# Moving the first chunk's preparation and the weight's quantising between the groups of a statistics pass

### What does this kernel compute?

```python
x = L0_attn_u                                   # 32 x 1024 x 512, f32
xn = layernorm(x)                               # mean and variance of each row
# the scan branch, u = xn
delta_r, Bm, Cm = split(xn @ W_x.T, [64, 80])   # 64 | 16 | 16 columns
delta = softplus(delta_r @ W_dt.T + b_dt)
A_bar = exp(delta[..., None] * -exp(log_A))
h[t] = A_bar[t] * h[t-1] + delta * Bm * xn      # along the 1024 rows, 16 states for each of 512 channels
attn = sum_n(h * Cm) + xn * D_param
# the fp8 branch
s = 448 / max|xn| over the WHOLE tensor;  xq = fp8(xn * s) / s
wq = the same for the weight, with its own maximum
out = x + attn + xq @ wq.T + bias
```

### What was edited?

The order of the statistics pass is kept, but after given groups each engine gets pieces of other work (PE_EARLY, ACT_EARLY, DVE_EARLY): the weights' transposes, the weight's maximum, scale and quantising (its two full-width sums go to Pool), the diagonal of D, the first chunk's normalising with a standard deviation from groups 0 to 7, its projection, softplus and delta times x. The global maximum is no longer formed from all rows' standard deviations, but as a maximum of square over variance (ratios), in three parts, after groups 10, 57 and 63; one square root of one column follows. The factor s is then multiplied into B of the first chunk, W_x, the normalising vectors and the first chunk's xnT. The first chunk's decays are computed ahead of the scale; its fp8 power and step and the bias rows move into the first chunk's scans. DVE's folds by scans become plain maximum reductions, one of 3 x 512 elements for a group's squares. The groups from 8 on are read with four neighbouring rows to a partition. The constants are loaded after two groups.

```diff
+PE_EARLY = {4: ["WxT", "WdtT"], 6: ["wmaxT"], 8: ["wmaxB"], 10: ["wT0", "wT1"], 12: ["wT2", "wT3"],
+            17: ["xnT0", "xnT1"], 19: ["xnT2", "xnT3"], 21: ["dbl"], 23: ["BT", "pre0"], 25: ["pre1"],
+            29: ["pre2"], 31: ["pre3"], 38: ["turn0", "turn1"], 40: ["turn2", "turn3"]}
+ACT_EARLY = {2: ["magnitude"], 5: ["WxT", "WdtT"], 11: ["wT0", "wT1"], 12: ["std"], 13: ["wT2", "wT3"],
+             15: ["norm0", "norm1"], 16: ["norm2", "norm3"], 18: ["xnT0", "xnT1"], 20: ["xnT2", "xnT3"],
+             22: ["dbl"], 24: ["BT", "abs0", "exp0"], 25: ["log0"], 26: ["abs1", "exp1"], 27: ["whole0", "log1"],
+             29: ["whole1"], 30: ["abs2", "exp2"], 31: ["log2"], 32: ["abs3", "exp3"], 33: ["whole2", "log3"],
+             35: ["whole3"]}
+DVE_EARLY = {4: ["wmax"], 7: ["wmax_row"], 9: ["w_scale"], 10: ["part_A"], 13: ["rstd"], 14: ["w_power"],
+             15: ["w_step"], 16: ["diagonal"], 26: ["sum0"], 28: ["lost0", "sum1"], 30: ["lost1"],
+             32: ["sum2"], 34: ["lost2", "sum3"], 36: ["lost3"], 39: ["turn0", "turn1"], 41: ["turn2", "turn3"],
+             57: ["part_B"]}
...
-        landing = [work[:, 0], work[:, 1], avals[:, 0], avals[:, 1], h[:, 0]]
-        stats = bT[:, 0].rearrange("p i d -> p (i d)")[:, 0:tiles * 6].rearrange("p (t s) -> p t s", s=6)
+        landing = [avals[:, 0], avals[:, 1], h[:, 0], h[:, 1], h[:, 2]]
...
+                if grp == WEIGHTS_AT:
+                    sp.dma_start(w_in, weight.rearrange("(j p) d -> p j d", p=P)).then_inc(consts_loaded, 16)
+                    sp.dma_start(Wx_in, W_x).then_inc(consts_loaded, 16)
+                    sp.dma_start(Wdt_in, W_dt.rearrange("(c p) r -> p c r", p=P)).then_inc(consts_loaded, 16)
+                    sp.dma_start(Aneg[:, :, :], log_A.rearrange("(c p) n -> p c n", p=P)).then_inc(consts_loaded, 16)
+                    with nc.allow_non_contiguous_dma(reason="two vectors of 512 numbers, a column for each block"):
+                        sp.dma_start(Dcol[:, :], D_param.rearrange("(c p) -> p c", p=P)).then_inc(consts_loaded, 16)
+                    for r in range(2):
+                        sp.dma_start(duT[r:r + 1, 1, 1], bias.rearrange("(o d) -> o d", o=1)).then_inc(consts_loaded, 16)
...
+                if grp in X_LOAD_AT:
+                    K = X_LOAD_AT.index(grp)
+                    sp.dma_start(xt[:, K], x_dram[K]).then_inc(x_loaded[K], 16)
+                if grp >= LANDINGS:
+                    wait(sp, own_done, OWN[grp - LANDINGS + 1])
+                    wait(sp, moments_ready, SC[grp - LANDINGS + 1])
+                source = x_dram if grp < chunks else x_rows
+                sp.dma_start(landing[j], source[grp]).then_inc(stat_x[j], 16)
...
+            pool.wait_ge(w_step_ready, 1)
+            g.tensor_tensor(wTf, wTf, wq[:, :, :], ALU.add).then_inc(w_shifted, 1)
+            pool.wait_ge(w_shifted, 1)
+            g.tensor_tensor(wq[:, :, :], wTf, wq[:, :, :], ALU.subtract).then_inc(wq_ready, 1)
...
+            def moment(b, k):
+                index, tile = SC[b] + k, GROUP - scalars[b] + k
+                if k == 0:
                     act.wait_ge(mean_ready, b + 1)
-                wait(act, squares_used, index - SQ_RING + 1)
-                wait(act, moments_ready, index - SQ_RING + 1)
-                a.activation(squares(index), landing[b % LANDINGS][:, tile], ACT.Square, bias=negmean[:, index:index + 1],
-                             accum_out=stats[:, b * GROUP + tile:b * GROUP + tile + 1, 2]).then_inc(moments_ready, 1)
+                    wait(act, squares_used, b - SQ_GROUPS + 1)
+                a.activation(squares(b)[:, k], landing[b % LANDINGS][:, tile], ACT.Square, bias=negmean[:, index:index + 1],
+                             accum_out=squared[:, index:index + 1]).then_inc(moments_ready, 1)
...
+                for name in ACT_EARLY.get(b, []):
+                    early(name)
             a.preload_act_table(ACT.Sqrt)
-            act.wait_ge(std_asked, 1)
-            a.activation(tmp2, tmp, ACT.Sqrt).then_inc(std_ready, 1)
-            a.activation(root, top_square, ACT.Sqrt).then_inc(std_ready, 1)
+            act.wait_ge(ratio_ready, 1)
+            a.activation(root[:, 0:1], highest[:, 5:6], ACT.Sqrt).then_inc(root_ready, 1)
             a.preload_act_table_set("natural_log_exp_and_others")
-            act.wait_ge(rstd_ready, 1)
-            for i in range(NC):
-                normalise(0, 0, i)
-            for name in FIRST_TURN + ["dbl", "BT"]:
-                event("pro", 0, name, 0, 0)
-            for what in ("abs", "exp", "log", "whole"):
...
-            own_mean = in_groups(mean)[:, :, 0:OWN_TILES]
-            link(v.tensor_tensor(in_groups(own_max), in_groups(own_max), own_mean, ALU.subtract))
-            link(v.tensor_tensor(in_groups(own_min), own_mean, in_groups(own_min), ALU.subtract))
-            link(v.tensor_tensor(own_max, own_max, own_min, ALU.max))
-            link(v.tensor_tensor(in_groups(own_max), in_groups(own_max), in_groups(rstd)[:, :, 0:OWN_TILES], ALU.mult))
-            link(v.tensor_reduce(amax2[:, 2:3], own_max, AX_X, ALU.max))
...
-            dve.wait_ge(xnT_ready, NC)
-            v.tensor_scalar(xnT[:, 0], xnT[:, 0], scales[:, 2:3], None, ALU.mult).then_inc(Wx_scaled, 1)
...
+            def w_scale():
+                bank = take("pro", 0, "wmaxB")
+                link(v.tensor_scalar(scales[:, 1:2], bank[:, 1:2], 1e-12, None, ALU.max))
+                dve.sem_inc(maximum_taken, 1)
+                link(v.reciprocal(scales[:, 3:4], scales[:, 1:2]))
+                v.tensor_scalar(scales[:, 3:4], scales[:, 3:4], FP8_MAX, None, ALU.mult).then_inc(w_scale_ready, 1)
+                dve.wait_ge(w_scale_ready, 1)
+                dve.wait_ge(weights_turned, 1)
+                v.tensor_scalar(WxT[:, :, RANK + NS:96], WxT[:, :, RANK + NS:96], scales[:, 3:4], None,
+                                ALU.mult).then_inc(Wx_ready, 1)
+            def ratios(b0, b1, column):
+                o, t = slice(OWN[b0], OWN[b1]), slice(SC[b0], SC[b1])
+                dve.wait_ge(own_done, OWN[b1])
+                dve.wait_ge(squares_used, b1)
+                link(v.tensor_scalar(var[:, t], squared[:, t], 1.0 / D, EPS, ALU.mult, ALU.add))
+                link(v.reciprocal(ratio[:, t], var[:, t]))
+                link(v.tensor_tensor(ratio[:, t], top_square[:, t], ratio[:, t], ALU.mult))
+                link(v.tensor_reduce(highest[:, column:column + 1], ratio[:, t], AX_X, ALU.max))
+                if o.start == o.stop:
+                    return
+                st = own_stats[:, o]
+                link(v.tensor_tensor(own_gap[:, o], st[:, :, 1], st[:, :, 4], ALU.subtract))
+                link(v.tensor_tensor(own_gap[:, o], own_gap[:, o], own_gap[:, o], ALU.mult))
+                link(v.tensor_tensor(own_sum[:, o], st[:, :, 1], st[:, :, 4], ALU.add))
+                link(v.tensor_tensor(own_var[:, o], st[:, :, 2], st[:, :, 5], ALU.add))
+                link(v.tensor_scalar(own_var[:, o], own_var[:, o], 1.0 / D, EPS, ALU.mult, ALU.add))
+                link(v.scalar_tensor_tensor(own_var[:, o], own_gap[:, o], 0.25, own_var[:, o], ALU.mult, ALU.add))
+                link(v.scalar_tensor_tensor(own_top[:, o], own_sum[:, o], -0.5, own_max[:, o], ALU.mult, ALU.add))
+                link(v.scalar_tensor_tensor(own_gap[:, o], own_sum[:, o], 0.5, own_min[:, o], ALU.mult, ALU.subtract))
+                link(v.tensor_tensor(own_top[:, o], own_top[:, o], own_gap[:, o], ALU.max))
+                link(v.tensor_tensor(own_top[:, o], own_top[:, o], own_top[:, o], ALU.mult))
+                link(v.reciprocal(own_gap[:, o], own_var[:, o]))
+                link(v.tensor_tensor(own_top[:, o], own_top[:, o], own_gap[:, o], ALU.mult))
+                link(v.tensor_reduce(highest[:, column + 1:column + 2], own_top[:, o], AX_X, ALU.max))
...
-                ins = v.tensor_scalar(diagD[:, c], ident[:, :], Dcol[:, c:c + 1], scales[:, 3:4], ALU.mult, ALU.mult)
-            ins.then_inc(diagD_ready, 1)
-            for i in range(NC):
-                add_log("pro", 0, 0, 0, i)
-            for i in range(NC):
-                lose_one("pro", 0, 0, i)
-            v.tensor_scalar(xq[:, 0].bitcast(U16), upper_half(xnT[:, 0]), EXPONENT_HIGH, None,
-                            ALU.bitwise_and).then_inc(power_ready, NC)
-            step(0, 0)
-            for i in range(NC):
-                times_x("pro", 0, 0, 0, i)
...
+            def own_tile(b):
+                index, x = OWN[b], landing[b % LANDINGS][:, 0]
+                dve.wait_ge(stat_x[b % LANDINGS], b // LANDINGS * 16 + 16)
+                v.bn_stats(own_stats[:, index], x)
+                v.tensor_reduce(own_max[:, index:index + 1], x, AX_X, ALU.max)
+                v.tensor_reduce(own_min[:, index:index + 1], x, AX_X, ALU.min).then_inc(own_done, 1)
+            def square_tiles(b):
+                dve.wait_ge(moments_ready, SC[b + 1])
```

(169 more changed lines are left out.)

323 lines of the change are left out of this document (122 added, 201 removed).

### What did one profiled run look like?

One profiled execution on the slowest core, in us unless ns is written; L12 is line 12 of the kernel. 1 busy time (PEld: TensorE's weight loads), 2 busy tenths in 40 slices (PEclk: granted clock), 3 DMA queues, 4 the chain that ended last, 5 costly groups with the idle time before them and its releaser, 6 DMA issues.

```text
span 1102.4 us, 17484 instructions; the slowest of 8 cores (1092.5 to 1102.4 us)
## 1 busy us (share of the span) xinstructions
PE 883.6 (80%) x6107; PEld 741.5 (67%) x6107; DVE 997.1 (90%) x1299; ACT 925.7 (84%) x1751; POOL 709.7 (64%) x315
## 2 busy tenths in 40 slices
PE   3697679893558887888889878888987888897997
PEld 3696678893246676677667666766766676776875
DVE  4999999999779899889989988998998899889987
ACT  1768857775479999899999979999997999999884
POOL 1000000000049899699979978997997799799996
PEclk9859866665769999999999999999999999999999
DMA  8999989993101211231331132113113211311311
GB/s 241 258 277 300 311 253 278 264 278 110 30 10 39 78 45 51 70 88 40 82 83 48 44 82 78 39 51 123 39 42 84 79 48 44 83 39 40 96 59 58
DMA packets 63245, 120.25 MB, mean 109 GB/s; under 512 B 5075, under 2 KB 5075, under 8 KB 63158
## 3 DMA queue, kind: packets, MB, share of 16 engines
q1 hardware_dynamic: 63158, 119.13, 37.4%
HBM read 110.47 MB, written 8.65 MB: 108 GB/s over the span
## 4 chain that ended last, share of the span: by engine, by line
PE 35%; ACT 26%; DVE 20%; issue 9%; DMA 6%; POOL 3%; SPq 0%; DVEq 0%; POOLq 0%; ACTq 0%
PE BP L1065 11%; ACT bT L517 10%; ACT avals L593 9%; PE Y L1026 7%; DVE h L872 6%; PE Y L984 5%; DVE xt L659 3%; DMA h<-in_L_attn_u 3%; PE Y L1043 2%; PE M L944 2%; POOL h L440 2%; DMA work<-in_L_attn_u 2%; DVE xnT L659 2%; PE BP L994 2%; DVE soft L800 2%
## 5 line engine op out<-in xcount | busy, mean ns | idle before, releaser
L440 POOL TENSOR_TENSOR h<-h,crep 128x1024 f32<-128x1024 f32 x256 | 603.3, 2391 | 83.8 <-DVE state L842 47.8
L1065 PE MATMUL BP<-ident,bT 128*128 128x128 f32 x2048 | 327.7, 283 | 99.9 <-DVE h L872 49.5
L517 ACT ACTIVATE bT<-duT,BT 128x512 f32<-128x512 f32 x512 | 363.8, 711 | 36.0 <-PE BP L1065 28.9
L1065 PEld LDWEIGHTS BP<-ident,bT 128*128 128x128 f32 x2048 | 229.8, 142 | 199.1 <-DVE h L872 107.4
L593 ACT ACTIVATE avals<-delta,Aneg 128x512 f32<-128x512 f32 x512 | 363.0, 710 | 0.0
L872 DVE TENSOR_TENSOR_SCAN h<-avals,state,BP 128x512 f32<-128x512 f32 x256 | 314.3, 1266 | 30.0 <-PE BP L1065 15.0
L872 DVE TENSOR_TENSOR_SCAN h<-avals,BP 128x512 f32<-128x512 f32 x256 | 304.7, 1211 | 35.7 <-ACT avals L593 23.6
L1026 PE MATMUL Y<-ident,h 128*128 128x128 f32 x2048 | 307.9, 274 | 2.8 <-POOL h L440 2.8
L1026 PEld LDWEIGHTS Y<-ident,h 128*128 128x128 f32 x2048 | 241.3, 141 | 3.5 <-POOL h L440 3.5
L410 POOL TENSOR_TENSOR delta<-soft,work 128x1024 f32<-128x1024 f32 x16 | 38.8, 2427 | 299.7 <-DVE work L808 299.7
L994 PEld LDWEIGHTS BP<-duT,h 128*128 128x128 f32 x384 | 69.0, 263 | 10.1 <-ACT h L533 10.1
(11 more groups left out here) (161 smaller groups left out, 1052.6 us busy)
## 6 DMA issues: line engine op xcount, KB each, us to landing
crep<-c_rows SPq DMA_DIRECT2D x128, 256.0 KB, 3.2
work<-in_L_attn_u SPq DMA_DIRECT2D x26, 1024.0 KB, 8.1
avals<-in_L_attn_u SPq DMA_DIRECT2D x26, 1024.0 KB, 8.3
h<-in_L_attn_u SPq DMA_DIRECT2D x12, 1024.0 KB, 8.3
xt<-in_L_attn_u SPq DMA_DIRECT2D x8, 1024.0 KB, 7.9
out<-xt SPq DMA_DIRECT2D x8, 1024.0 KB, 7.0
h<-in_L_ffn_weight SPq DMA_DIRECT2D x1, 1024.0 KB
c_rows<-dbl SPq DMA_DIRECT2D x8, 32.0 KB, 7.1
```

The costliest lines, as they stand in the source:

```text
L440: g.tensor_tensor(hn, hn, crep[:, step % NCREP].unsqueeze(1).to_broadcast([P, NC // 2, L]), ALU.mult).then_inc(prod_done, 1)
L517: ins = a.activation(bT[:, s % 2, i], duT[:, q, i], ACT.Copy, scale=BT[:, q, i, n:n + 1])
L1065: last = t.transpose(BP[unit % NBP][:, j * P:(j + 1) * P], bT[:, buffer, j, c * P:(c + 1) * P], ident[:, :])
```

### How long did it take before?

| what | value |
|---|---|
| busy over the span | PE 80%, DVE 90%, ACT 84%, Pool 64% |
| 60 to 120 us, core 2 | DVE busy 59.09 of 60, ACT 48.30, PE 49.61 at a granted clock of 0.77; DMA share 0.95, 292 GB/s |
| 318.2 to 418.0 us, core 3 | ACT busy 96.59 of 99.80, DVE 90.87, Pool 92.31 |
| fold by a scan of 256 + 256 elements (L659, xt from delta) | 96 times, mean 672 ns |
| ACT bT from duT, 128x512 (L517) | 512 times, mean 711 ns |
| ACT waits for PE's means (L540 from BP), 20 to 255 us | 58.5 us in 39 waits, longest 6.0 |

### What was predicted before the run?

The prediction took the DVE-bound statistics pass (59.09 of 60 us busy) and the serial stretch behind it, where no engine is full, to set the time: 1100 - 41 + 2 + 2 = 1063 us, range 1051 to 1077.

### Faster or slower?

Run time went down by 1.7%.

The changed kernel takes 1082.1 us (median of 4 runs, 1081.16 to 1083.17) against 1100.34 us before (4 runs): a ratio of 0.9825 (95% interval 0.9813 to 0.9837), 18.2 us less. The forecast was 1063 us, 37 us less, with a range of 1051 to 1077: the direction holds, half of the gain is missing.

What follows compares the result with a forecast made beforehand.

Steps and rivals of the forecast that it cites:

- the serial stretch: From the last square to the first scan, where no engine is full: 55.9 us become 14.6, removing 41 us.
- The step between them: Behind the last square, only the last maximum reduction was put before the small closing operations, at 1.7 us.
- The pass: Statistics pass over 64 groups: starts near 8 us instead of 23.2 and ends near 264 us, as before.
- The sum of DVE's work: In the statistics pass, 3.5 us a group, 224 us for 64 groups, plus about 26 us of early work in between.
- collisions: In the statistics pass, 6 us for PE, full at half clock, getting early transposes and products, and ACT getting 24 us more.
- The rival named in the forecast: PE at half clock and in-order waits stretch the pass over 1 us per early piece: 1106 us; slower, chance 0.04.
- The first chunk: Power, step and bias rows, some 5 us of DVE, move into the first chunk, where DVE isn't full; 2 us show.

### Why the prediction had the direction right and the size wrong

**The main cause of the measured outcome: the first chunk's preparation left the serial stretch.** With only that put back behind the statistics pass the kernel took 1104.84 us, 1.0017 times the kernel before, where the changed kernel's ratio is 0.9825: that move is worth 1.9%, 21 us, and everything else in the change nets to nothing (a shorter ending by 13.4 us, paid back by 6.8 us in the pass and 7.3 us in the chunks). With the move, 11.9 us are left from the last maximum reduction to the first scan, instead of 55.0.

**The serial stretch (forecast: 55.9 us from the last square become 14.6, 41 us less).** The pieces fit: from the last reduction to the first scan 12.9 us were forecast and 11.9 came. The step between them did not: one reduction of 1.7 us was put behind the last square, and it is 7.9 us (269.1 to 277.0), as DVE still has a tile of its own and three reductions of squares to do.

**The pass (forecast: last square near 264 us, last reduction near 266).** This is the step that failed most. The reduction ended at 277.0 us, 11 us later. The sum of DVE's work was nearly right: 222 us for the 64 groups against 224, and 27 us in between against 26; DVE is busy 248.7 of the 277.0 us. What was mis-sized is its idle time: 28.3 us against 8 for the first landing and 6 for collisions. 8.5 us pass before the first group lands, 1.7 before the second, 9.0 before the third, which comes behind the constants, and 4.0 us go in a wait for ACT's softplus. The forecast took "the pass starts at 8 instead of 23" as 15 us of gain. In truth two groups ran, and the third landed at 23.0 us; in the kernel before, where the constants came first, the third had landed at 22.2. In these 23 us DVE had done 9.2 us of work there, and 3.7 here.

**What the pass is made of.** The kernel before had DVE busy 242.6 of its first 263.2 us. So of the 13.8 us that this stretch grew, 6.1 are work of DVE (the groups got 11 us shorter in all, but the early pieces take 27 us, where 9 us stood ahead of the pass) and 7.7 are idle time. On every core of the changed kernel DVE is busy 248.5 to 249.0 us; its idle time is 19.5 to 28.4, and the slowest core sets the kernel's time. Moving the constants did not close the gap: loaded after five groups instead of two, the kernel took 1082.2 us, the same, and the waits came back later as 5.8 and 4.1 us. With half of the bytes from the sixth group on as well it took 1079.2 us, 3 us less, and DVE was full from 100 us on either way. Every piece of DVE's put between the groups lengthens the pass: it ended 7.3 us sooner when the preparation (7.1 us of DVE) was taken out.

**The rival named in the forecast did not come.** It put PE at half clock, 3.6 us a group, and the in-order waits of the early pieces as what would stretch the pass. From 220 to 240 us the changed kernel's core 3 had a granted clock of 1.00 (2.4 GHz), PE busy 11.15 of 20 us, DVE 20.00 of 20. Where the clock was low, DVE still had next to no gaps: 19.42 of 20 us busy at a clock of 0.51, and 40.00 of 40 at 0.65, with PE busy 36.09, in the kernel with the constants after five groups. Of the in-order waits DVE shows 4.0 us. Taking the minimum over its own tile (some 35 us in all) from DVE gave 11 us, so the next limit, of PE, ACT or transfers, lies about that far below DVE; which of them it is stays open.

**The first chunk (forecast: 5 us of DVE move in, 2 us show).** First scan to the end grew by 8.3 us, 784.2 to 792.5. The bias rows account for nearly all of it: in one row behind the sixth scan they held DVE 5.7 us. Next in DVE's order is the operation that empties the bank into which PE has to transpose (305.44 to 306.11 us); PE, which waits for this bank and not for a scan, goes on at 306.21 us, and PE and ACT had stood 7.0 us each. Put ahead of the first scan, the bias rows made the kernel 1077.5 us, 5.4 us less by the ratios, and the chunks took 783.3 us. The failed step was to count them, by their duration before (2.8 us), among pieces that mostly fall into slack: they double while GpSimd works, and PE, and ACT behind it, depend on what DVE does right after them.

**Why they double.** The scaling and the cast took 1.48 and 2.22 us in the first chunk, and ended within 0.3 us behind a sum of GpSimd each; ahead of the scans they took 0.47 and 0.41. The diagonal took 5.6 us beside GpSimd's two sums for the weight and 1.1 us away from them, while the reductions beside the same sums kept their 1.74 us. The Trainium skill, page "SBUF — State Buffer", section "Who interferes with whom", states that copies, casts and tensor-by-scalar operations can take both of DVE's port pairs, of which one is shared with GpSimd and locked for a whole instruction, and that a reduction on trn2 never contends. The trace agrees on both counts, with the numbers above. With the diagonal made five groups earlier, away from GpSimd's sums, the kernel gained some 3 us (ratio 0.9796, interval 0.9775 to 0.9817, which overlaps the changed kernel's), so the gain itself is not clear of the noise.

### What carries over to other kernels?

Work put "between" the steps of a pass is only free on engines that have gaps there: count the pass as the busiest engine's sum plus its idle time at the start, and move pieces to other engines first; here 27 us of DVE pieces in a DVE-bound pass, where 9 us had stood ahead of it, cost more than the 11 us that its lighter reductions gave. Moving the preparation still paid, as it lengthens the pass by 7 us and shortened the serial stretch behind it by 30. An earlier start counts only from where the stream is unbroken, not from the first operation. Price a short copy, cast or scaling on DVE by what runs on GpSimd at its new place, and don't put several in one row into a loop in which one engine's results free another's buffers.

### What did the runs show of the hardware?

Not expected was how much GpSimd's work lengthens short operations of DVE: four 128x128 scalings took 1.1 us alone and 5.6 us behind GpSimd's sums of 4.1 us each; a cast of 2 x 512 elements took 0.41 us alone and 2.22 us. And half of the transfers' bytes left DVE's pace in the pass unchanged (from 180 to 220 us 40.00 of 40 us busy at 139 GB/s as at 292 GB/s).
